# A decoder layer's window attention: values stationary in four column groups, fp32 probabilities moving, in place of three half-precision rounds

**Trace summary.** How to read it: one execution, slowest core, us unless ns; L and a number is a source line. 1 busy time by engine, 2 the same in 40 slices (tenths; PEclk the granted TensorE clock), 3 DMA queues, 4 the chain that set the end, 5 groups by cost and what they waited for, 6 DMA issues and landing times.

```text
span 699.3 us, 24195 instructions
## 1 busy us (share of the span) xinstructions
PE 586.7 (84%) x8066; PEld 484.0 (69%) x8066; DVE 517.7 (74%) x2067; ACT 470.3 (67%) x1309; POOL 475.0 (68%) x622
## 2 busy tenths in 40 slices
PE   1899999999999873888888888796759999999384
PEld 1678888888888762665665656565549998889162
DVE  2898989889888632559999999657856777667274
ACT  3799999999899942567777777443127776676022
POOL 4667899999988973234486767464615777677574
PEclk9999999999999995889999999788969999999697
DMA  9420000000200001233546454424577566672393
GB/s 295 121 56 3 2 4 3 2 3 16 55 2 3 3 1 46 55 85 106 161 141 204 143 193 152 146 92 132 186 210 226 158 163 206 177 205 95 126 342 135
DMA packets 53641, 77.80 MB, mean 111 GB/s; under 512 B 8456, under 2 KB 42512, under 8 KB 52880
## 3 DMA queue, kind: packets, MB, share of 16 engines
q1 hardware_dynamic: 42768, 56.50, 27.7%
q0 software_dynamic: 7632, 16.87, 6.8%
q10 hardware_dynamic: 3120, 2.88, 1.2%
HBM read 48.62 MB, written 27.49 MB: 109 GB/s over the span
## 4 chain that ended last, share of the span: by engine, by line
PE 25%; DVE 19%; issue 7%; POOL 3%; SPq 2%; DMA 2%; ACT 2%; DVEq 0%; ACTq 0%; POOLq 0%
PE bank L2307 6%; DVE mnx L1542 4%; PE bank L2334 4%; PE bank L2323 2%; PE bank L1777 2%; PE bank L2274 2%; DVE we_lo L1582 2%; SPq L1313 1%; PE bank L1849 1%; PE bank L1942 1%; POOL x_rows L1393 1%; PE bank L2344 1%; SPq L2100 1%; PE bank L2317 1%; DVE min_hl L1549 1%
## 5 line engine op out<-in xcount | busy, mean ns | idle before, releaser
L2116 POOL DMA_INDIRECT y_rows<-front,ix x95 | 93.7, 986 | 51.3 <-DVE ix L2220 25.1
L566 ACT ACTIVATE sc<-sc,mn 128x128 f32<-128x128 f32 x256 | 82.6, 417 | 2.2 <-DVE mn L785 2.2
L1393 POOL DMA_INDIRECT x_rows<-rows,slot_ix x64 | 65.4, 1023 | 18.5 <-issue 12.6
L2141 ACT ACTIVATE gT<-bank 128x512 f16<-128x512 f16 x95 | 56.3, 595 | 27.0 <-DVE eh_lo L2224 22.3
L785 DVE CUSTOM_DVE_ANT_0 sc<-bank,rel 128x128 f32<-128x128 f32 x256 | 57.5, 285 | 0.8 <-issue 0.5
L794 DVE TENSOR_TENSOR pT_lo<-bank,pT_hi 128x512 f16<-128x512 f32 x64 | 43.1, 675 | 5.2 <-ACT pT_hi L573 5.0
L969 PE MATMUL bank<-hT,w_hi 128*128 128x128 f16 x384 | 42.6, 225 | 1.2 <-POOL hT L376 0.9
L2216 DVE COPY front<-bank 128x256 f32<-128x256 f32 x63 | 26.7, 424 | 22.8 <-PE bank L2334 22.5
L573 ACT ACTIVATE pT_hi<-bank 128x512 f16<-128x512 f32 x64 | 38.5, 604 | 4.5 <-PE bank L928 4.2
L1542 DVE TENSOR_REDUCE mnx<-bank 128x4 f32<-128x512 f32 x64 | 39.6, 680 | 2.6 <-PE bank L1826 2.6
L928 PE MATMUL bank<-ident,sc 128*128 128x128 f32 x256 | 39.4, 276 | 1.1 <-DVE k_lo L775 1.1
(11 more groups left out here) (318 smaller groups left out, 2317.1 us busy)
## 6 DMA issues: line engine op xcount, KB each, us to landing
east<-in_experts SPq DMA_DIRECT2D x32, 384.0 KB, 3.4
hT<-x_rows SPq DMA_DIRECT2D x95, 129.0 KB
rows<-xhl SPq DMA_DIRECT2D x16, 512.0 KB, 4.3
hT<-y_rows SPq DMA_DIRECT2D x16, 512.0 KB, 5.3
x_rows<-pad_block SPq DMA_DIRECT2D x32, 129.0 KB, 2.5
wst<-in_wcat SPq DMA_DIRECT2D x8, 256.0 KB, 7.0
front<-in_ctx_t SPq DMA_DIRECT2D x16, 128.0 KB, 2.9
out<-fin ACTq DMA_DIRECT2D x16, 128.0 KB, 4.1
```

What stands on the lines that cost most here:

```text
L566: done = act.activation(sc[:, g, j], sc[:, g, j], ACT.Exp, bias=mn[:, n % 2, g, j:j + 1], scale=-1.0)
L1393: pool.indirect_dma_start(shared.x_rows, bass.IndirectOffsetOnAxis(ap=slot_ix[:, n, k:k + 1], axis=0), rows4[:, q, k], None).then_inc(shar ...
L2116: pool.indirect_dma_start(c.y_rows, bass.IndirectOffsetOnAxis(ap=ix[:, n % IX], axis=0), yo[:, n % YO], None, bounds_check=NDEST - 1, oob_ ...
L2141: act.activation(gT[:, n % U], GT_BANK[n % len(GT_BANK)], ACT.Copy).then_inc(gt_r, 1)
```

**Old kernel.**

| | before |
|---|---|
| median of 3 runs | 701.56 us (699.95 to 704.01) |
| profiled execution | 701.17 us, span 699.3 us |
| TensorE busy, whole span | 586.7 us (84%) |
| VectorE busy | 517.7 us (74%) |
| ScalarE busy | 470.3 us (67%) |
| GpSimd busy | 475.0 us (68%) |
| ScalarE `pT_hi` copy (L573), 64 of them | 38.5 us, 604 ns each |
| VectorE `pT_lo` subtraction (L794), 64 of them | 43.1 us, 675 ns each |
| ScalarE copy of the turned result `oT` (L1464, second stage) | 592 ns median |

**Task.**

```python
def _window_attention(q, k, v, rel_bias):            # 16 heads of 16
    ...
    # s[w, b, h, pos] = q[pos] . k[pos + w - 32] / 4 + rel_bias[w + 32, h], 65 offsets
    attn = jax.nn.softmax(scores, axis=0)
    def out_step(acc, aw):
        a, w = aw
        vs = jax.lax.dynamic_slice_in_dim(vp, w, S, axis=2)
        return (acc + a[..., None] * vs, None)
    out, _ = jax.lax.scan(out_step, jnp.zeros_like(qh), (attn, jnp.arange(NWIN)))
    return out.transpose(0, 2, 1, 3).reshape(B, S, D_MODEL)
h = _layernorm(x, ln_g, ln_b)
lin_out = _linear_attention(...)
win_out = _window_attention(h @ wq_loc + bq_loc, h @ wk_loc + bk_loc, h @ wv_loc + bv_loc, rel_bias)
gate = sigmoid(relu(concat([lin_out, win_out, h]) @ wg1 + bg1) @ wg2 + bg2)
out = gate * lin_out + (1.0 - gate) * win_out
return out @ wo + bo + x
```

**Change tried.** The values of a tile become stationary: per group of heads four matmuls load 32 columns each, one head into each of four column groups, and 128 columns of fp32 probabilities move. The values stay in fp32 in rows of `NH * 17 + 32` words with a column of ones per head, in three buffers. The transposed probabilities are copied once, as fp32: groups 0 and 2 by ScalarE, 1 and 3 by VectorE. The result comes out with the head's features on the partitions, so ScalarE copies it to SBUF (`oT_`) and TensorE turns it back with four fp32 transposes (`heads_back`); the scaling by the reciprocal is done in two halves. The rounding of the values (`vhi` on ScalarE, `vlo` on GpSimd) and of the probabilities goes.

```diff
-            vloc_hi = s1("vloc_hi", [P, 2, NH, HD + 1], F16)
-            vloc_lo = s1("vloc_lo", [P, 2, NH, HD + 1], F16)
+            vloc = s1("vloc", [P, 3, VROW])
+            vloc_heads = vloc[:, :, 0:NH * (HD + 1)].rearrange("p b (h d) -> p b h d", h=NH)
...
-            pT_hi = s1("pT_hi", [P, 2, GH, P], F16)
-            pT_lo = s1("pT_lo", [P, 2, GH, P], F16)
+            pT = s1("pT1", [P, 2, GH, P])
+            oT = s1("oT1", [P, NG * P])
...
-                    def pT_high(n, g):
+                    def pT_copy(n, g):
                         if live(n):
                             act.wait_ge(pT_ps[g], n + 1)
                             wait(act, pv_ps, NG * n + g - 1)
-                            act.activation(pT_hi[:, g % 2], pT_bank[g][:].rearrange("p (h k) -> p h k", h=GH), ACT.Copy).then_inc(pThi_r[g], 1)
+                            act.activation(pT[:, g % 2], pT_bank[g][:].rearrange("p (h k) -> p h k", h=GH), ACT.Copy).then_inc(pT_rd[g], 1)
+
+                    def oT_(n):
+                        if live(n):
+                            act.wait_ge(pv_ps, NG * (n + 1))
+                            wait(act, o_ps, n)
+                            act.activation(oT[:], o_bank[:], ACT.Copy).then_inc(oT_r, 1)
...
-                        pT_high(i - 4, 0)
+                        pT_copy(i - 4, 0)
                         z1hi(i - 6)
                         qhi(i - 2)
-                        pT_high(i - 4, 1)
-                        vhi(i - 3)
+                        oT_(i - 5)
...
-                    def p_low(n, g):
-                        if live(n):
-                            dve.wait_ge(pThi_r[g], n + 1)
+                    def pT_copy(n, g):
+                        if live(n):
+                            dve.wait_ge(pT_ps[g], n + 1)
                             wait(dve, pv_ps, NG * n + g - 1)
-                            dve.tensor_tensor(pT_lo[:, g % 2], pT_bank[g][:].rearrange("p (h k) -> p h k", h=GH), pT_hi[:, g % 2],
-                                              ALU.subtract).then_inc(pT_rd[g], 1)
+                            dve.tensor_copy(pT[:, g % 2], pT_bank[g][:].rearrange("p (h k) -> p h k", h=GH)).then_inc(pT_rd[g], 1)
 
                     def rs(n):
                         if live(n):
-                            dve.wait_ge(pv_ps, NG * (n + 1))
+                            dve.wait_ge(o_ps, n + 1)
                             wait(dve, pv_rd, n - 1)
                             dve.reciprocal(rsum[:, n % 2], o_heads[:, :, HD]).then_inc(pv_rec, 1)
...
-                            dve.tensor_tensor(lw[:, s, 1].rearrange("p (h d) -> p h d", h=NH), o_heads[:, :, 0:HD],
-                                              rsum[:, s].unsqueeze(2).to_broadcast([P, NH, HD]), ALU.mult).then_inc(pv_rd, 1)
+                            shares = rsum[:, s].rearrange("p (g m b) -> p m g b", g=NG, m=2)
+                            for m, done in ((0, lw_half), (1, pv_rd)):
+                                dve.tensor_tensor(lw[:, s, 1, m * P:(m + 1) * P].rearrange("p (g b d) -> p g b d", g=NG, b=2), o_halves[:, m, :, :, 0:HD],
+                                                  shares[:, m].unsqueeze(3).to_broadcast([P, NG, 2, HD]), ALU.mult).then_inc(done, 1)
...
                         lw0(i - 5)
+                        qlo(i - 2)
                         rs(i - 5)
-                        p_low(i - 4, 0)
                         lw1(i - 5)
-                        qlo(i - 2)
-                        p_low(i - 4, 1)
+                        pT_copy(i - 4, 1)
...
                             for j, h in enumerate(group_heads(g)):
-                                for t, (pp, vv) in enumerate(((pT_hi, vloc_hi), (pT_hi, vloc_lo), (pT_lo, vloc_hi))):
-                                    last = pe.matmul(o_bank[:, h * (HD + 1):(h + 1) * (HD + 1)], pp[:, g % 2, j], vv[:, s, h],
-                                                     start=t == 0, stop=t == 2)
+                                last = pe.matmul(o_bank[VW * j:VW * (j + 1), g * P:(g + 1) * P], vloc[:, n % 3, h * (HD + 1):h * (HD + 1) + VW],
+                                                 pT[:, g % 2, j], start=True, stop=True)
                             last.then_inc(pv_ps, 1)
+
+                    def heads_back(n):
+                        if live(n):
+                            pe.wait_ge(oT_r, n + 1)
+                            for g in range(NG):
+                                last = pe.transpose(o_bank[:, g * P:(g + 1) * P], oT[:, g * P:(g + 1) * P], ident[:])
+                            last.then_inc(o_ps, 1)
...
                         kv(i - 4)
+                        heads_back(i - 5)
                         token_major(i - 3, "PJ1", C_KVLIN, 2 * D)
                         branches_T(i - 5)
```

More of the change, by code:

```diff
@@ L216, in decoder_kernel @@
             vlin = s1("vlin", [P, 2, D + 1])
-            vloc = s1("vloc", [P, 2, D])
-            vloc_hi = s1("vloc_hi", [P, 2, NH, HD + 1], F16)
-            vloc_lo = s1("vloc_lo", [P, 2, NH, HD + 1], F16)
+            vloc = s1("vloc", [P, 3, VROW])
+            vloc_heads = vloc[:, :, 0:NH * (HD + 1)].rearrange("p b (h d) -> p b h d", h=NH)
             share, bo2 = s1("share", [P, P], F16), s1("bo2", [P, 2 * D], F16)
@@ L281, in decoder_kernel @@
             k_bank = room["PJ5"][:, 0:KT * P].rearrange("p (k t) -> p k t", k=KT)
-            o_heads = o_bank[:, 0:NH * (HD + 1)].rearrange("p (h d) -> p h d", h=NH)
+            o_heads = o_bank[:].rearrange("p (x w) -> p x w", x=NH)
+            o_halves = o_bank[:].rearrange("p (g m b w) -> p m g b w", g=NG, m=2, b=2)
             def per_group(name):
@@ L291, in decoder_kernel @@
             qhi_r, khi_r = sem("qhi_r"), sem("khi_r")
-            sc_part, sc_exp, pThi_r = per_group("sc_part"), per_group("sc_exp"), per_group("pThi_r")
+            sc_part, sc_exp = per_group("sc_part"), per_group("sc_exp")
             sc_ps, sc_rd = [filled[f"S{g}"] for g in range(NG)], [emptied[f"S{g}"] for g in range(NG)]
             pT_ps, pT_rd = [filled[f"P{g}"] for g in range(NG)], [emptied[f"P{g}"] for g in range(NG)]
-            vhi_r, vlo_r = sem("vhi_r"), sem("vlo_r")
+            oT_r, o_ps, lw_half = sem("oT_r"), sem("o_ps"), sem("lw_half")
             pv_ps, pv_rec, pv_rd = sem("pv_ps"), sem("pv_rec"), sem("pv_rd")
@@ L348, in _ @@
                     pool.memset(vlin[:, :, D:D + 1], 1.0).then_inc(setup, 1)
-                    pool.memset(vloc_hi[:, :, :, HD:HD + 1], 1.0).then_inc(setup, 1)
-                    pool.memset(vloc_lo[:, :, :, HD:HD + 1], 0.0).then_inc(setup, 1)
+                    pool.memset(vloc_heads[:, :, :, HD:HD + 1], 1.0).then_inc(setup, 1)
+                    pool.memset(vloc[:, :, NH * (HD + 1):], 0.0).then_inc(setup, 1)
                     pool.wait_ge(setup, 5)
@@ L445, in z1lo @@
                             pool.tensor_tensor(z1_lo[:, s], z1f[:, s], z1_hi[:, s], ALU.subtract).then_inc(z1lo_r, 1)
-                    def vlo(n):
-                        if live(n):
[L449 to L453, removed]
                     def xn_(n):
@@ L487, in _ @@
                         xn_(i)
-                        vlo(i - 3)
                         x1(i - 8)
@@ L522, in hThi @@
                             act.activation(hT[:, n, 0], hTf[:, n % 2], ACT.Copy).then_inc(hThi_ready, 1)
[L524 to L529, removed]
                     def kqe(n):
@@ L683, in _ @@
                             x1T_(2)
-                        pT_high(i - 4, 2)
+                        pT_copy(i - 4, 2)
                         exps(i - 3, 0)
@@ L687, in _ @@
                         kqe(i - 3)
-                        pT_high(i - 4, 3)
                         hTf_(i)
@@ L742, in vloc_ @@
                             wait(dve, rows_in, 16 * (1 - n))
-                            wait(dve, vlo_r, n - 1)
-                            dve.tensor_tensor(vloc[:, n % 2], room["PJ2"][:, 0:D], rows[:, 2 * D:3 * D], ALU.add).then_inc(emptied["PJ2"], 1)
+                            wait(dve, pv_ps, NG * (n - 2))
+                            dve.tensor_tensor(vloc_heads[:, n % 3, :, 0:HD], room["PJ2"][:, 0:D].rearrange("p (h d) -> p h d", h=NH),
+                                              rows[:, 2 * D:3 * D].rearrange("p (h d) -> p h d", h=NH), ALU.add).then_inc(emptied["PJ2"], 1)
                     def kqb(n):
@@ L880, in _ @@
                         maxes(i - 4, 2)
-                        p_low(i - 5, 2)
                         kfl(i - 3)
                         maxes(i - 4, 3)
-                        p_low(i - 5, 3)
+                        pT_copy(i - 5, 3)
                         kqr(i - 4)
@@ L932, in weighted @@
                         if live(n):
-                            s = n % 2
                             pe.wait_ge(pT_rd[g], n + 1)
                             if g == 0:
-                                pe.wait_ge(vlo_r, n + 1)
+                                pe.wait_ge(emptied["PJ2"], n + 1)
```

(7 more changed lines are left out.)

**Estimate beforehand.** TensorE was taken to bound the first stage: about 1.0 us more per tile, 16 us over 16 tiles, less 3 to 4 us for shortened waits and pipeline emptying, giving 714 us, range 704 to 722.

**After the run.** Change in run time: +1.7%.

The changed kernel takes 713.57 us (median of 10 runs, 709.34 to 718.54) against 702.00 us before (10 runs, 697.13 to 704.71). The ratio is 1.0167, with a 95% interval of 1.0130 to 1.0204: 11.6 us slower by the medians. The profiled execution took 710.53 us, its span is 708.7 us.

The account below looks back on a forecast made before the run.

Parts of the forecast that it names:

- That TensorE sets the pace of the first stage: First stage: TensorE busy for all 40.00 us from 100 to 140 us, tiles every 13.6 us or so.
- The turning back: TensorE, once per tile: four fp32 transposes of the result, taken as 0.47 us.
- The products: TensorE, four groups per tile: about 0.45 us per group, 0.14 more than before, 0.56 us per tile.
- The longer chain: First stage, copy to two scaling products: fits into TensorE's other products; nothing added, perhaps some tenths of a us per tile.
- The relief of 3 to 4 us: Set against 16 us: small waits shortened by lighter ScalarE and VectorE, and the emptying of the pipeline.
- The strongest way to the other side: First stage: free entry to column groups, relieved engines remove 0.3 us open time, shorter drain: about 699 us; faster 0.08.
- the open 0.3 us per tile: First stage: time between TensorE's instructions in which it is not busy, only about 0.3 us per tile.

**Why the prediction was right.**

The kernel became slower because TensorE, which the trace shows busy throughout in the steady part of the first stage, got 0.98 us more work per tile: neighbouring tiles are 14.83 us apart instead of 13.85. Over the tiles from the first to the last that made 11.96 us in the trace, and the median rose by 11.6 us, from 702.0 to 713.6. The prediction was 714 us.

**That TensorE sets the pace of the first stage** held. The spacing of tiles was put at 13.6 us; it was 13.85 in the steady part, which the sum did not use. Over three tiles VectorE's busy time fell from 37.52 to 34.78 us, ScalarE's from 39.46 to 37.76 and GpSimd's from 38.97 to 37.76, which is 0.91, 0.57 and 0.40 us per tile, and the step grew all the same. The prediction gave ScalarE about 1 us; it was 0.57, and this made no difference.

**The turning back** was taken as 0.47 us of TensorE per tile, from four fp32 transposes of the kernel before. It takes 0.44 us. Put into the kernel before as four transposes that nobody waits for, it alone moved the step from 13.85 to 14.29 us, and the first stage grew by 4.03 us from its first tile to its last.

**The products** were taken as 0.45 us per group in place of 0.31, 0.56 us per tile more. With the turning back left out, the step was 14.39 us: 0.54 us per tile for the products. In the changed kernel a group takes 0.45 us, 0.10 of it before the first product. The sum was right, but it does not fall evenly on the four groups: three cost about 0.16 us more each, and the one behind the scores, whose products use 32 rows, only about 0.06, because a gap of 0.10 us stood behind the scores already. What the prediction did not see either is how a group's time divides. With the products done twice, the second four cost 0.22 us, so the other 0.23 us of a group come with the switch from full columns to column groups and back. With two groups side by side the step fell from 14.83 to 14.69 us. The Trainium skill says, in "TensorEngine Tiling (Array Packing)", section Key Properties, that a change of the tiling mode drains TensorE; the traces agree, with a gap of 0.10 us ahead of each group that follows full products.

The twelve half-precision products that went had been cheap: they started 0.02 to 0.03 us apart, although each loaded 128 columns of probabilities and moved 17. The Trainium skill says on the same page, section Instruction Overhead, that a matmul of one moving column takes as long as one of 60; at 0.31 us for the twelve, 0.026 each, the trace fits that, for a half-precision product of 128 columns takes 0.055 us in the same timeline, and 60 of 128 columns would be 0.026. Three rounds in place of one therefore looked like a large waste and was 0.31 us a group.

**The longer chain** of ScalarE's copy, turning back, reciprocal and scaling was given nothing, with some tenths of a us left open. In the steady part it costs nothing: the scaled result is ready at 147.74 us, 0.3 us before TensorE comes to its transposes at 148.05. With ScalarE's copy taken out of the chain the step stayed at 14.83 us, and only the last tile came 0.87 us earlier. At the end of the stage the chain does cost something: the last two steps are 11.74 and 11.71 us where they were 10.61 and 11.71 before, and ahead of both TensorE waits 0.96 us for the scaled result. They take 23.45 us together, 22.67 without the copy and 21.57 with neither the copy nor the turning back. The kernel without the copy took 708.4 us, below what its first stage explains by about 3 us; it passed other data to the later stages, and this part stays open.

This is the line of the changed kernel on which the 147.74 us rest, the two scalings of VectorE merged in one row that starts at 147.25 and lasts 0.49:

```profile
147.25 0.49 DVE L798 TENSOR_TENSOR lw<-bank,rsum 128x128 f32<-128x128 f32 x2
```

**The relief of 3 to 4 us** that was set against 16 us is of the right size, for 11.96 were measured, but not for the reason given, so the closeness of 714 to 713.6 us is partly luck. The prediction expected a lighter ScalarE and VectorE to shorten small waits, and something from the emptying of the pipeline. Sixteen tiles have 15 steps between them, 14.7 us at 0.98. The kernel before had two steps of 14.26 and 14.52 us, in which TensorE waited for ScalarE's copy of the key-value product; the changed kernel has 14.83 there too, only 0.57 and 0.31 more. These waits went without a lighter ScalarE as well: with the four transposes alone added to the kernel before, the same steps were 14.28 and 14.29 us and had no wait. The first step grew by 0.19 us and the last by nothing. The last but one grew by 1.13 us, so the emptying of the pipeline as a whole became longer.

**The strongest way to the other side**, a time of about 699 us, asked that entering column groups cost nothing and that the relieved engines close the open 0.3 us per tile. The entry costs 0.10 us in each of the three groups that follow full products, and of the 0.3 us some 0.2 were not waits for those engines: the gaps of about 0.10 us ahead of the scores and behind them stand in the changed kernel as they did before.

**What to carry to other kernels.**

Find the engine whose step sets the pace, and count a change by what it adds to that engine alone; here some 1.9 us per tile taken off three other engines bought nothing in the steady part, and 0.98 us on TensorE was paid there in full. Count the start-to-start time of small products before replacing them: twelve that start 0.025 us apart are 0.31 us, and four fp32 products with a change of tiling mode are 0.45. Where column groups are used, put as many products as possible behind one entry: counted with the gap ahead, two groups side by side took 0.67 us and two apart 0.90. Look at what the products leave behind, too: of these 0.23 us the step got back 0.14, because one gap stayed behind the scores.

When a part is smaller than the scatter of whole runs, read it from the step of an instruction that comes once per tile. Here the runs of one kernel spread over 8 to 9 us, and the steps of 13.85, 14.29, 14.39 and 14.83 us repeated to 0.01 us.

**What the runs showed of the hardware.**

Four fp32 products of 128 moving columns in four column groups took 0.22 us when they followed four others, and 0.45 us when they stood between full products: the switch into column groups and out again was as dear as the products. Behind products of 32 rows a gap of 0.10 us stood whether full products or column groups followed.

Two parts of the change do not add up over the stage as they do in the step. The transposes alone lengthened it by 4.03 us from first to last tile, the products alone by 4.30, and the whole change by 11.96. Of the 3.6 us that the two parts lack, 1.1 lie in the two steps in which the kernel before waited for ScalarE, where each part alone adds next to nothing, and 2.1 in the last two steps, which each part alone shortens and both together, with the longer chain, lengthen by 1.13.
